# Graph layers: attention output kept transposed, norm applied behind the output product

### Which function is being tuned?

```python
x = _layernorm(x + sage_two_layers(x, src, dst, ...))        # node stage and two mean stages
# attention layer (heads H=4, D=128, HC=512)
kj = k[src] + e
alpha = einsum('ehd,ehd->eh', q[dst], kj) / sqrt(D)          # softmax over the edges of one dst
msg = (v[src] + e) * attn[:, :, None]
out = segment_sum(msg, dst) + (x @ Wskip + bskip)            # 512 wide
mu, var = mean and variance of out over the 512
normed = (out - mu) * rsqrt(var + 1e-5) * ln_g + ln_b
x = _layernorm(x + elu(normed @ Wlin + blin + x))
```

### Which lines change?

- Attention output: the skip product and the sum over the run are formed transposed, per head, with the weights as the stationary side (`skipped`, `summed`). The four transposes of the normalised row, its copy and the statistics of the row go away.
- First norm: the output weights are centred once (`Wgc_s`, with a 129th column of 1/512 that gives the mean). ScalarE copies and squares the 512-wide output, VectorE adds the squares of the four heads, TensorE sums them over the partitions by a one-column product, and the root is applied to the product of the output weights as VectorE adds the residual.
- First and last columns are kept by two small VectorE copies in place of four row stores per tile.
- Lookups: in a turn with the further gather GpSimd issues one index transfer, not two; the last seven lookups and the index arithmetic behind them move to the next stage.
- Fill: while no tile b is live, logits alternate between two banks.

```diff
+        LOOK_AT = NT + 3
+        B_LOOKS = 2 * TILES - 4 * R - LOOK_AT
 ...
-                for t in range(2 * it, 2 * it + 2):
+                slot = 2 * it - min(it // 6, 4 * R)
+                for t in range(slot, slot + (1 if brings else 2)):
...
+        def logit_bank(a):
+
+            return VB if a < LAG and a % 2 else PB
...
-            def turned(c):
-
-                after(pe, "d_on", c)
-                after(pe, "d_onT", c - 1)
+            def skipped(b):
+
+                after(pe, "d_sq", b - 2)
                 for h in range(H):
-                    t = pe.transpose(hs(OTB, h), hs(d_on[c % 4], h), ident[:])
-                t.then_inc(step("d_pO"), 1)
+                    pe.matmul(hs(OB[b % 2], h), hs(Wskip_s, h), X(b, 1), start=(h == 0), stop=False)
+
+            def summed(b):
+
+                after(pe, "d_same", b)
+                after(pe, "d_vex", b)
+                for h in range(H):
+                    t = pe.matmul(hs(OB[b % 2], h), hs(d_vex, h), d_same[b % 2], start=False, stop=(h == H - 1))
+                t.then_inc(step("d_pN"), 1)
+
+            def rows_of_products(o, ob):
+
+                for h in range(H):
+                    t = pe.matmul(o, hs(ob, h), Wgc_s[:, h, :], start=(h == 0), stop=(h == H - 1))
+                return t
+
+            def products(c):
+
+                after(pe, "d_ob", c)
+                after(pe, "d_z", c - 1)
+                if c == 0:
+                    pe.wait_ge(step("g_wg"), 1)
+                rows_of_products(LB[:, 0:D + 1], d_ob[c % 2]).then_inc(step("d_pY"), 1)
+
+            def squares(c):
+
+                after(pe, "d_red", c)
+                after(pe, "d_var", c - 1)
+                pe.matmul(SB[:, 0:1], d_ss[c % 2], Wgc_s[:, 0, D:D + 1], start=True, stop=True).then_inc(step("d_pS"), 1)
...
-                    after(pe, "d_on", b - 2)
-                    pe.matmul(OB[b % 2][:], X(b, 1), Wskip_s[:], start=True, stop=False)
+                    skipped(b)
...
-                    after(pe, "d_al", a - 1)
-                    pe.matmul(PB[:], X(a, 0), Aqk_s[:], start=True, stop=False)
-
-                if live(c) and a < NT:
-                    turned(c)
+                    after(pe, "d_al", a - 1 if a > LAG else a - 2)
+                    if a == 1:
+                        after(pe, "g_fol", 0)
+                    pe.matmul(logit_bank(a)[:], X(a, 0), Aqk_s[:], start=True, stop=False)
+
+                if live(c):
+                    products(c)
...
+                if live(c) and a < NT:
+                    squares(c)
                 if live(b):
-                    after(pe, "d_same", b)
-                    after(pe, "d_vex", b)
-                    pe.matmul(OB[b % 2][:], d_same[b % 2], d_vex, start=False, stop=True).then_inc(step("d_pN"), 1)
-
-                if live(c) and a >= NT:
-                    turned(c)
+                    summed(b)
...
-                if live(c):
-                    after(pe, "d_onT", c)
-                    after(pe, "d_z", c - 1)
...
-            def normalised(c):
-
-                after(act, "d_nm", c)
-                after(act, "d_pO", c - 4)
-                saved(act, dma_co, 4, c - 4)
-                act.activation(d_on[c % 4], OB[c % 2][:], ACT.Identity, scale=scr[c % 8][:, RS:RS + 1],
-                               bias=d_nm[c % 2]).then_inc(step("d_on"), 1)
+            def turned(c):
+
+                after(act, "d_pN", c)
+                after(act, "d_pY", c - 2)
+                after(act, "d_red", c - 2)
+                act.activation(d_ob[c % 2], OB[c % 2][:], ACT.Copy).then_inc(step("d_ob"), 1)
+                after(act, "d_red", c - 1)
+                act.activation(d_sq, OB[c % 2][:], ACT.Square).then_inc(step("d_sq"), 1)
...
+            def squares(c):
+
+                after(v, "d_sq", c)
+                v.tensor_reduce(d_ss[c % 2], d_sq.rearrange("p (h e) -> p e h", h=H), AX.X, ALU.add).then_inc(step("d_red"), 1)
+                ob = d_ob[c % 2].rearrange("p (h e) -> p h e", h=H)
+                if c < NT - 1:
+                    v.tensor_copy(f_cols[:, 0, :, c], ob[:, :, P - 1]).then_inc(step("d_cols"), 1)
+                if c > 0:
+                    v.tensor_copy(f_cols[:, 1, :, c - 1], ob[:, :, 0]).then_inc(step("d_cols"), 1)
+
+            def row_variance(c):
+
+                after(v, "d_m2", c)
+                after(v, "d_pS", c)
+                v.tensor_scalar(d_var[c % 2], SB[:, 0:1], d_m2, 0.0, ALU.subtract, ALU.max).then_inc(step("d_var"), 1)
...
-                    after(v, "d_pY", d)
+                    after(v, "d_rs", d)
                     after(v, "d_x1c", d)
-                    v.tensor_tensor(d_z[d % 2], LY, d_x1c[d % 4], ALU.add).then_inc(step("d_z"), 1)
+                    v.scalar_tensor_tensor(out=d_z[d % 2], in0=LY, scalar=d_rs[d % 2], in1=d_x1c[d % 4], op0=ALU.mult,
+                                           op1=ALU.add).then_inc(step("d_z"), 1)
```

More of the change, by code:

```diff
@@ L176, in gnn_kernel @@
         d_vex = carve(HC)
-        d_on = [carve(HC) for _ in range(4)]
-        d_onT = carve(HC)
+        d_ob = [carve(HC) for _ in range(2)]
+        d_sq = carve(HC)
+        d_ss = [carve(P) for _ in range(2)]
+        d_one = carve(P)
+        Wgc_s = carve(H * (D + 1)).rearrange("p (h d) -> p h d", h=H)
         d_junk = carve(BLK)
@@ L184, in gnn_kernel @@
         d_out = [carve(D) for _ in range(4)]
-        scr = [carve(4) for _ in range(8)]
-        d_st, d_st2 = carve(6), carve(6)
+        d_st2 = carve(6)
         d_mv2 = [carve(2) for _ in range(2)]
-        d_nm, d_nm2 = ([carve(1) for _ in range(2)] for _ in range(2))
-        d_lw, d_lw2, d_rs2 = (carve(1) for _ in range(3))
+        d_nm2, d_var, d_rs = ([carve(1) for _ in range(2)] for _ in range(3))
+        d_lw, d_m2, d_lw2, d_rs2 = (carve(1) for _ in range(4))
         g_fol, g_msk = (carve(-(-NT // GT) * (P + 1)) for _ in range(2))
@@ L192, in gnn_kernel @@
         g_cut = [carve(4) for _ in range(2)]
-        f_T, f_H, f_on, f_onT, f_vT, f_vH, f_junk = (carve(HC) for _ in range(7))
-        f_s, f_mt, f_mh = carve(8), carve(4 * H), carve(4 * H)
+        f_cols = carve(2 * HC).rearrange("p (s h t) -> p s h t", s=2, h=H)
+        f_ob, f_sq, f_vT, f_vH, f_junk = (carve(HC) for _ in range(5))
+        f_ss = carve(P)
+        f_mt, f_mh = carve(4 * H), carve(4 * H)
         f_same, f_neg = carve(P), carve(P)
[L196 to L199, removed]
+        f_m, f_mc, f_M, f_d, f_e, f_w, f_rd, f_wn = (carve(8) for _ in range(8))
+        f_mv2 = carve(2)
+        f_st2 = carve(6)
+        f_lw, f_m2, f_var, f_rs, f_lw2, f_rs2, f_nm2 = (carve(1) for _ in range(7))
         f_x1, f_x1c, f_z, f_z1, f_t, f_sum, f_out = (carve(D) for _ in range(7))
@@ L288, in dma_ve @@
             return step(f"dma_ve{k}")
-        dma_ea, dma_xs, dma_xd, dma_co = ([sem(f"{n}{k}") for k in range(4)]
-                                          for n in ("dma_ea", "dma_xs", "dma_xd", "dma_co"))
-        dma_cs = [sem(f"dma_cs{k}") for k in range(8)]
+        dma_ea, dma_xs, dma_xd = ([sem(f"{n}{k}") for k in range(4)] for n in ("dma_ea", "dma_xs", "dma_xd"))
         dma_f, dma_fx, dma_fo = sem("dma_f"), sem("dma_fx"), sem("dma_fo")
@@ L851, in b_dve, with look_up @@
                                            op0=ALU.mult, op1=ALU.mult).then_inc(step("b_nm3"), 1)
+        LOOK_AT = NT + 3
+        B_LOOKS = 2 * TILES - 4 * R - LOOK_AT
+        assert 0 < B_LOOKS < NT and TILES >= 6 * 4 * R
+        def look_up(g, e):
+            g.indirect_dma_start(out=look[:, 0, e:e + 1], out_offset=None, in_=redirect,
+                                 in_offset=bass.IndirectOffsetOnAxis(ap=idx[:, SRC, e:e + 1], axis=0),
+                                 bounds_check=N - 1, oob_is_err=False).then_inc(dma_k[e % 4], 16)
         def b_pool(g):
@@ L897, in b_pool @@
                     node_row(it)
-                if it % 6 == 5 and it < 96:
+                brings = it % 6 == 5 and it < 6 * 4 * R
+                if brings:
                     gather_src(g, it // 6 // R, it // 6 % R)
-                for t in range(2 * it, 2 * it + 2):
+                slot = 2 * it - min(it // 6, 4 * R)
+                for t in range(slot, slot + (1 if brings else 2)):
                     if t < NT:
@@ L904, in b_pool @@
                         redirect_rows(split_i[:], tail_i[:, 1:2], t % 4)
-                    elif t >= TILES and t - TILES < NT:
-                        if t == TILES:
+                    elif t >= LOOK_AT:
+                        if t == LOOK_AT:
                             for k in range(4):
                                 g.wait_ge(dma_p[k], 16 * len(range(k, NT + 1, 4)))
[L909 to L912, removed]
+                        look_up(g, t - LOOK_AT)
             g.wait_ge(s_row, 16 * (TILES // 8 + (1 if spread < E else 0)))
[L914 to L923, removed]
         NG = NT // R + 1
@@ L995, in a_pool @@
                     gather_src(g, s, r)
```

(132 more changed lines are left out.)

58 lines of the change are left out of this document (8 added, 50 removed).

### Where does the old version spend its time?

How to read it: one execution, slowest core, us unless ns; L and a number is a source line. 1 busy time by engine, 2 the same in 40 slices (tenths; PEclk the granted TensorE clock), 3 DMA queues, 4 the chain that set the end, 5 groups by cost and what they waited for, 6 DMA issues and landing times. The chain is left out here.

```text
span 1629.9 us, 33886 instructions
## 1 busy us (share of the span) xinstructions
PE 1502.5 (92%) x7879; PEld 1046.4 (64%) x7879; DVE 1291.4 (79%) x6158; ACT 1177.9 (72%) x3174; POOL 1029.4 (63%) x1038
## 2 busy tenths in 40 slices
PE   4999999999999998899789977999999999999985
PEld 3777777777777776788556643555555555555543
DVE  5999999999999999566568864777777777777773
ACT  2999999999999998344257751677777777777773
POOL 2888888868888885577177627456555555556421
PEclk9999999999999999899989998999999999999997
DMA  2567666654444443233169863233333333333220
GB/s 79 143 162 154 158 155 163 153 152 149 149 147 149 149 148 125 61 96 95 58 195 291 283 213 93 79 85 89 88 90 86 86 89 89 89 83 89 72 51 8
DMA packets 156183, 199.52 MB, mean 122 GB/s; under 512 B 36159, under 2 KB 79342, under 8 KB 156070
## 3 DMA queue, kind: packets, MB, share of 16 engines
q1 hardware_dynamic: 127450, 160.43, 32.6%
q0 software_dynamic: 27200, 36.26, 10.2%
q10 hardware_dynamic: 1420, 1.60, 0.3%
HBM read 106.66 MB, written 100.07 MB: 127 GB/s over the span
## 5 line engine op out<-in xcount | busy, mean ns | idle before, releaser
L1379 POOL DMA_INDIRECT big<-x_tab,look x196 | 199.1, 1016 | 92.9 <-issue 36.8
L1396 POOL DMA_INDIRECT out_dram<-big,idx x98 | 99.5, 1015 | 222.6 <-PE pb L1448 146.4
L737 PEld LDWEIGHTS pb<-MG_s,big 128*128 128x128 f32 x832 | 149.5, 189 | 128.6 <-ACT big L770 112.5
L737 PE MATMUL pb<-MG_s,big 128*128 128x256 f32 x832 | 207.4, 392 | 26.6 <-ACT big L770 26.5
L746 ACT ACTIVATE big<-big 128x128 f32<-128x128 f32 x416 | 180.2, 482 | 0.0
L1668 DVE CUSTOM_DVE_ANT_0 big<-pb,big,zero 128x128 f32<-128x128 f32 x392 | 120.3, 348 | 72.7 <-PE pb L1491 72.5
L719 PE MATMUL pb<-C_s,big 128*128 128x128 f32 x832 | 161.6, 276 | 0.0
L720 PE MATMUL pb<-Ws1c_s,big 128*128 128x128 f32 x832 | 161.4, 276 | 0.0
L868 POOL TENSOR_TENSOR big<-big,cl 128x512 f32<-128x512 f32 x104 | 133.6, 1284 | 36.8 <-DVE big L842 35.8
L1108 POOL DMA_INDIRECT big<-h1e_tab,hidx x98 | 97.9, 999 | 73.0 <-POOLq L1916 33.0
L1508 PEld LDWEIGHTS pb<-Wg_s,big 128*128 128x128 f32 x784 | 103.8, 194 | 49.9 <-issue 41.9
(11 more groups left out here) (356 smaller groups left out, 4017.1 us busy)
## 6 DMA issues: line engine op xcount, KB each, us to landing
big<-in_x_dram SPq DMA_DIRECT2D x104, 256.0 KB
x_tab<-big SPq DMA_DIRECT2D x98, 256.0 KB
out_dram<-big SPq DMA_DIRECT2D x98, 256.0 KB, 2.1
c_ve<-ve_tab SPq DMA_DIRECT2D x98, 256.0 KB, 2.8
ve_tab<-c_ve SPq DMA_DIRECT2D x66, 256.0 KB
h1e_tab<-a_rows SPq DMA_DIRECT2D x25, 256.0 KB, 2.6
x_tab<-a_rows SPq DMA_DIRECT2D x25, 256.0 KB
big<-in_edge_attr_dram SPq DMA_DIRECT2D x97, 64.0 KB
```

Source lines behind the costliest of these rows:

```text
L737: t = pe.matmul(o, b_x1T[:, r * P:(r + 1) * P], MG_s[:], start=True, stop=True)
L1379: g.indirect_dma_start(out=o, out_offset=None, in_=x1_tab, in_offset=bass.IndirectOffsetOnAxis(ap=look[:, a, j:j + 1], axis=0), bounds_che ...
```

### What were the times without the change?

| What | Value |
|---|---|
| Time, median of 3 (lowest, highest) | 1630.11 us (1629.76, 1630.32) |
| Profiled execution | 1631.72 us, span 1629.9 us |
| Granted TensorE clock, mean | 0.979 |
| TensorE, VectorE, ScalarE, GpSimd busy | 1502.5, 1291.4, 1177.9, 1029.4 us |
| Node stage, 60 to 600 us: TensorE, VectorE, ScalarE, GpSimd busy | 511.1, 529.8, 501.2, 443.2 of 540 us |
| Mean stages 700 to 800 us, 840 to 960 us: TensorE busy | 99.8 of 100, 117.9 of 120 us |
| Attention stage, 1080 to 1560 us: TensorE, VectorE, ScalarE, GpSimd busy | 477.4, 362.0, 350.8, 270.1 of 480 us |
| Fill and drain, 960 to 1010 us and 1560 to 1630 us: TensorE busy | 33.0 of 50, 45.3 of 70 us |
| Attention stage, mean of one: 512-wide copy L1620, normalise L1565, row statistics L1756 | 590, 766, 695 ns |

### Did it help?

New time over old: 0.9894, so faster.

| What | Before | After |
|---|---|---|
| Time, median (lowest, highest) | 1630.11 us (1629.76, 1630.32) | 1613.09 us (1611.23, 1613.57) |
| Ratio, with its 95% interval | | 0.9894 [0.9877, 0.9911] |
| Profiled execution, span | 1631.72 us, 1629.9 us | 1612.87 us, 1610.7 us |

A forecast was written before the change was run, and what follows sets the result against it. The prediction took TensorE's instruction stream to bound the attention stage. Savings of 20 (turns), 9 (node stage), 4 (fill) and 5 us (end) sum to 38 us, giving 1592 us, range 1574 to 1609 us.

The forecast's parts named there:

- the node stage: Node stage: one index transfer fewer in the sixteen turns with an extra gather gives back about 9 us of 11.5 us waits.
- the turn: Attention stage: a TensorE turn falls by about 0.23 us, from 5.95 to 5.72 us, 20 us over 88 turns.
- drain and end: End of the kernel: row stores' landing and serial normalise, transpose, copy leave the last chain, one-column steps enter: about 5 us less.
- the fill: Fill: TensorE waits 4.3 us for the logits' bank, five times; the second bank gives back about 4 us.
- two products in the longer form: Attention turn: two products change from two 512-column pieces (0.86 us) to eight 128-column pieces (0.89 us), +0.06 us together.
- the 129th column: Attention turn on TensorE: the added column of the centred output weights costs about 0.01 us.
- The rival: Attention stage: ScalarE and VectorE's round, about 6.3 us with hand-overs, replaces TensorE as limit, 1643 us; slower kernel given 0.05.
- no new wait: Attention turns: ScalarE and VectorE's round takes about 5.1 us by starts, below TensorE's turn, so no new wait.

### Why was the prediction half right?

**The cause of what was measured.** The kernel went from 1630.11 to 1613.09 us; 1592 us were predicted, with 1609 as the upper bound. By the traces, 12.1 of the 19.2 us of span came from the 86 steady attention turns, where TensorE's stream became 0.14 us shorter per turn, and 9.5 us from the node stage. Drain (the turns that take no new tile) and end (from the last row's output on) gave 5.3 us back. That TensorE sets the turn, and that the removed transposes shorten it, was right; that the turns with an extra gather stall the node stage was right. The sum failed in three terms: the turn, drain and end, and the fill.

**The turn: the one-column product was mis-sized.** The prediction priced the new sum over squares at 0.14 us, by the start of the next instruction behind a small product of the kernel before, and so had the turn fall by 0.23 us, 20 us over 88 turns. The turn fell from 5.95 to 5.80 us, 12.1 us over the 86 steady turns. The terms by starts: transposes -0.44, two products in the longer form +0.07 (forecast +0.06), the 129th column nothing, the one-column product +0.14, and 0.08 to 0.09 more in the product behind it. With the one-column product left out, plain turns took 5.58 us and the 86 steady turns 18.9 us less; with it moved ahead of another product, that product grew by 0.09 us and the turn stayed at 5.80. So the product costs 0.22 us, not 0.14. The small product used as a price, with four moving columns, was itself followed by another small one, so that a cost behind it does not show in its own 0.14 us. The trace of the kernel before shows that cost in the rows behind the pair:

```profile
1595.07 1.10 PE L1474 MATMUL pb<-Wskip_s,big 128*128 128x512 f32 x2
1596.01 1.02 PE L1498 MATMUL pb<-big 128*128 128x512 f32 x2
```

From the pair's start at 1594.71 to 1596.01, where the instruction behind their follower starts, it is 1.30 us. Such a 512-column follower takes 0.86 us elsewhere, so the two small products cost 0.44 us, 0.22 each.

The Trainium skill, page "TensorE: Matmul & The Clock Gate", section "LDWEIGHTS (loading the stationary operand)", says that a weight load takes about its number of columns over 1.2, in ns, and that the contraction dimension does not matter. By that, an estimate for the two weight loads of 128 columns that the one-column product brings is 0.21 us; the runs' 0.22 us agree with that size. In the trace of the kernel after, the eight weight loads behind the one-column product are busy for 0.97 us, 0.19 for one alone, so they start 0.11 us apart. That the weight load is what holds the following product was not shown by a run of its own.

**Node stage: right.** 9 us were forecast from sixteen waits of 11.5 us together; 9.5 us came. With the second index transfer and the lookups put back, the sixteen waits came back (11.6 us), the stage grew by 7.8 us and the time by 7.4 us. The sixteen turns themselves account for 10.3 us in both directions: first turn to last 603.1 us before the change, 592.7 after it, 603.1 with the transfers put back.

**Drain and end: the wrong sign.** "About 5 us less" counted the steps that leave the last chain and did not look at where the new ones stand in each engine's order. It came out as 5.3 us more. In the drain the one-column product stood behind the next tile's run sum and values, so that VectorE waited 0.53 us for it in a turn: moved ahead of them, the drain turn fell from 5.43 to 5.07 us and the drain from 71.6 to 67.9 (68.6 before the change). At the end ScalarE scaled the saved rows behind the last row's output. TensorE stood idle 4.77 us ahead of the run sums that read them, then ran these at 0.43 us a pair in place of 0.22. With the drain's order mended and the scaling a turn earlier besides, the end took 18.7 us in place of 22.8 (21.0 before the change), the drain 68.4 us, and the kernel 1606.4 us in one execution. Drain and end together are then 87.1 us against 89.6 before the change, which is the sign that was forecast and half of the size.

**Fill: 1.7 us, not 4.** A second bank for the logits was to take away a wait in each turn of the fill (the turns that have only new tiles), 4 us in all. It did: plain fill turns fell from 3.31 to 2.97 us, and from tile 3's copy on ScalarE to tile 11's the fill fell from 31.7 to 28.0 us. But the stretch ahead of that grew from 16.1 to 18.1 us. In the timeline of the kernel after, one early turn takes 6.8 us, with a wait of its own and products at nearly twice their time:

```profile
975.37 0.49 PE L1466 MATMUL pb<-ident,big 128*128 128x128 f32 x3
977.82 1.62 PE L1505 MATMUL pb<-Aqk_s,big 128*128 128x512 f32 x2 [1.96 <-DVE big L1714]
979.24 1.92 PE L1511 MATMUL pb<-Aqe_s,big 128*128 128x512 f32 x2
...
982.13 0.55 PE L1466 MATMUL pb<-ident,big 128*128 128x128 f32 x3
982.51 1.02 PE L1505 MATMUL pb<-Aqk_s,big 128*128 128x512 f32 x2
...
985.48 1.02 PE L1505 MATMUL pb<-Aqk_s,big 128*128 128x512 f32 x2
```

The wait of 1.96 us is new, and the prediction had no term for it: the second tile's logits now lie in the bank that holds the first run tables, and wait until VectorE has read these (`after(pe, "g_fol", 0)` in the change). The granted clock was then 0.56 to 0.58 from 978 to 982 us, against 1.00 just before. In further traces with the same fill this turn took 4.9 us where the clock of these microseconds was 1.00, and 7.7 us where it was 0.50, so that the whole fill took 45.1 to 47.9 us, against 47.8 before the change. The new product that centres the output weights also lies in the fill, 0.89 us. All this is read from traces; no run separated it.

**The rival did not come.** The round of ScalarE and VectorE taking over as the limit would have meant 1643 us. TensorE stayed busy 456 of 460 us, and even in turns of 5.58 us, with the one-column product left out, 435.5 of 440. The forecast of no new wait was right for TensorE in the steady turns, though VectorE's reduction took 1.04 us and brought VectorE to 85%.

### What carries over to other kernels?

Price a small product by what the next instruction behind it loses too: measure from its start to the end of its follower, against the same follower without it. A change that puts a step onto a cross-engine chain should be walked through the drain and the end as well as the steady turn, because there the in-order queues have nothing else to hide behind; moving two such steps, with no work changed, was worth about 7 us here (1613.09 to 1606.4, the latter one execution). A wait that repeats as often as one event of the program (sixteen waits, sixteen turns with an extra gather) gave the best forecast of all the terms.

### What did the runs show of the hardware?

- A float32 product with one moving column on a 128-column weight block costs TensorE 0.14 us by starts and 0.08 to 0.09 us in the product that follows, of the eight-piece or of the two-piece form: 0.22 us, by a run without it.
- VectorE's reduction of 128x512 float32 over the four heads, which reads elements 512 bytes apart, took 1.04 us; the row statistics over 512 elements in order took 0.695 us in the kernel before. No run varied the stride.
- After 4.77 us of idleness TensorE's pairs of 128-column pieces took 0.43 us each, with a granted clock of 0.54 from 1589.0 to 1592.4 us. Where filler had run up to them, or where only 1.2 us of idleness came before, they took 0.22 us at a granted clock of 1.00; that is the ratio of the clock's two levels, 1.2 and 2.4 GHz. With 3.78 us of idleness before them, in the kernel with the drain's order mended alone, most pairs ran at 0.22 us and the last two at 0.41, the granted clock being 1.00 up to 1589 us and 0.51 in the microsecond after.
